# Edge-list windows loaded per group in the first aggregation instead of in the projection phase, and loop branches with a hint

### What is the reference?

```python
x:   (20000, 256) f32;  src, dst: (10000,) int32, sorted by dst
def gat_conv(x, src, dst, W, a_s, a_d, b, heads, ch):
    h = (x @ W).reshape(-1, heads, ch)
    e = leaky_relu(al_s(h)[src] + al_d(h)[dst], 0.2)
    alpha = softmax of e over the edges with the same dst
    return segment_sum(alpha[:, :, None] * h[src], dst) + b
h1 = relu(gat_conv(layernorm(x), ..., W1, heads=4, ch=64))
x  = x + gat_conv(h1, ..., W2, heads=1, ch=256)
z  = layernorm(x);  w = softmax(z @ Wr + br)
for each expert e of 8:
    h = relu(bn(z @ W1[e] + b1[e])); h = relu(bn(h @ W2[e] + b2[e]))
    x += w[:, e] * (h @ Wo[e] + bo[e])
```

### What was edited?

The window loads leave the first phase except for the first three groups' 24, which SyncE issues in its last turns there. The other 17 groups' windows are loaded by SyncE within the first aggregation, three groups ahead, each group after its turn's load of rows; three semaphores count them by slot. GpSimd and VectorE wait for the group's windows, and VectorE computes `place` for one group at a time in place of once for all 160 tiles. The loops of `ring`, of `groups` and of the experts' `supers` are written with an announced back edge (`hint_back_edge=True`); `ring` can leave one turn more to straight code, which SyncE's ring in the aggregation does.

```diff
--- before.py
+++ after.py
@@ -21,9 +21,10 @@
 GROUP = 8
 QUAD = 32
 SUPER = 4
-
-
-def ring(eng, count, front, back, slots=2):
+WINDOWS_AHEAD = 3
+
+
+def ring(eng, count, front, back, slots=2, spare=0):
 
 
 
@@ -32,9 +33,9 @@
     for i in range(slots):
         front(i + 1, (i + 1) % slots, (i + 1) // slots)
         back(i, i, 0)
-    turns = (count - 1) // slots
+    turns = (count - 1) // slots - spare
     if turns > 1:
-        with eng.Fori(1, turns) as k:
+        with eng.bass.Fori(1, turns, engines=[eng.engine], hint_back_edge=True) as k:
             for q in range(slots):
                 front(slots * k + q + 1, (q + 1) % slots, k + (q + 1) // slots)
                 back(slots * k + q, q, k)
@@ -152,6 +153,7 @@
 
         bo3 = sb(top, "bo3", [2 * QUAD + NE, D], F32R)
 
+        window_loaded = [sem(f"window_loaded{b}") for b in range(WINDOWS_AHEAD)]
         with ExitStack() as tables:
             tile_base = sb(tables, "tile_base", [P, NT])
             starts_i = sb(tables, "starts_i", [1, NT], I32)
@@ -168,6 +170,14 @@
 def row_view(table, i, rows=P * SUPER, per=SUPER):
 
     return table[bass.ds(i * P * SUPER, rows), :].rearrange("(p j) d -> p j d", j=per)
+
+
+def fill_window(sp, v, t, b):
+
+
+    first = sp.value_load(v["starts_i"][0:1, bass.ds(t, 1)], min_val=0, max_val=v["E"])
+    sp.dma_start(v["windows"][:, bass.ds(t, 1), :],
+                 v["edge_list"][bass.ds(first, TILE), :].unsqueeze(1)).then_inc(v["window_loaded"][b], 16)
 
 
 def phase_edges_and_layer1(v):
@@ -226,7 +236,7 @@
         const_ready, ends_ready, pairs_ready, list_stored = (S(n) for n in ("const_ready", "ends_ready", "pairs_ready", "list_stored"))
         before_ready, before_used, counted, falls_ready, starts_ready = (
             S(n) for n in ("before_ready", "before_used", "counted", "falls_ready", "starts_ready"))
-        window_loaded = S("window_loaded")
+        window_loaded = v["window_loaded"]
         pe_set, att_ready, dve_set = S("pe_set"), S("att_ready"), S("dve_set")
         x_loaded = [S(f"x_loaded{b}") for b in range(4)]
         h_stored = [S(f"h_stored{b}") for b in range(4)]
@@ -264,19 +274,19 @@
                 else:
                     sp.dma_start(xin[b][:], row_view(x, i)).then_inc(x_loaded[b], 16)
 
-            def fill_windows(i, b, k):
+            def list_and_windows(i, b, k):
                 if isinstance(i, int) and i == 0:
                     sp.wait_ge(pairs_ready, 1)
                     sp.dma_start(edge_list[0:E, :].rearrange("(p c) t -> p c t", c=ECOLS), pairs[:]).then_inc(list_stored, 16)
-                    sp.wait_ge(list_stored, 32)
-                    sp.wait_ge(starts_ready, 1)
-                for j in range(NT // NSUPER):
-                    t = i * (NT // NSUPER) + j
-                    first = sp.value_load(starts_i[0:1, bass.ds(t, 1)], min_val=0, max_val=E)
-                    sp.dma_start(windows[:, bass.ds(t, 1), :],
-                                 edge_list[bass.ds(first, TILE), :].unsqueeze(1)).then_inc(window_loaded, 16)
-            ring(sp, NSUPER, load, fill_windows, 4)
-            sp.wait_ge(window_loaded, 16 * NT)
+                first = last - WINDOWS_AHEAD
+                if isinstance(i, int) and first <= i < last:
+                    if i == first:
+                        sp.wait_ge(list_stored, 32)
+                        sp.wait_ge(starts_ready, 1)
+                    for j in range(GROUP):
+                        fill_window(sp, v, (i - first) * GROUP + j, i - first)
+
+            ring(sp, NSUPER, load, list_and_windows, 4)
             for b in range(4):
                 sp.wait_ge(h_stored[b], 16 * (NSUPER // 4))
 
@@ -716,17 +726,17 @@
                     if u < GROUP and not (isinstance(g, int) and g + 1 >= NG):
                         weigh(g + 1, (b + 1) % SLOTS, k + (b + 1) // SLOTS, u)
                     if u < GROUP and not (isinstance(g, int) and g + 2 >= NG):
-                        select(g + 2, (b + 2) % SLOTS, u)
+                        select(g + 2, (b + 2) % SLOTS, k + (b + 2) // SLOTS, u)
             for u in range(GROUP):
-                select(0, 0, u)
+                select(0, 0, 0, u)
             for u in range(GROUP):
                 weigh(0, 0, 0, u)
-                select(1, 1, u)
+                select(1, 1, 0, u)
             turns = (NG - 2) // SLOTS
             for g in range(SLOTS):
                 body(g, g, 0)
             if turns > 1:
-                with eng.Fori(1, turns) as k:
+                with eng.bass.Fori(1, turns, engines=[eng.engine], hint_back_edge=True) as k:
                     for b in range(SLOTS):
                         body(SLOTS * k + b, b, k)
             for g in range(SLOTS * turns, NG):
@@ -756,7 +766,16 @@
                     sp.wait_ge(agg_ready, (g + 1) * GROUP)
                     sp.dma_start(tile_rows(v["x2_table"], g), res[b][:]).then_inc(res_stored[b], 16)
 
-            ring(sp, NG, load, stores_later(store, NG, SLOTS), SLOTS)
+            store_before = stores_later(store, NG, SLOTS)
+
+            def windows_and_store(g, b, k):
+                if not (isinstance(g, int) and g + WINDOWS_AHEAD >= NG):
+                    sp.wait_ge(v["window_loaded"][b], 16 * GROUP * (k + 1))
+                    for j in range(GROUP):
+                        fill_window(sp, v, (g + WINDOWS_AHEAD) * GROUP + j, b)
+                store_before(g, b, k)
+
+            ring(sp, NG, load, windows_and_store, SLOTS, 1)
             for b in range(SLOTS):
                 sp.wait_ge(res_stored[b], 16 * ((NG - b + SLOTS - 1) // SLOTS))
 
@@ -773,6 +792,7 @@
 
             def gather(g, b, k):
                 wait_count(pool, sums_ready, (g - 2) * GROUP)
+                pool.wait_ge(v["window_loaded"][b], 16 * GROUP * (k + 1))
                 nc.gpsimd.tensor_copy(sources[b][:], windows[:, bass.ds(g * GROUP, GROUP), 0]).then_inc(pool_chain, 1)
                 hold(pool, pool_chain, g + 1, v["waits_passed"])
                 for j in range(GROUP):
@@ -789,7 +809,7 @@
 
         @block.scalar
         def _(act):
-            def select(g, b, u):
+            def select(g, b, k, u):
                 if u == 6:
                     act.wait_ge(selp_ready, g + 1)
                     wait_count(act, ad_ready, g)
@@ -825,16 +845,19 @@
 
             nc.vector.tensor_scalar(bad_far[:], v["bad"][:], float(NOWHERE), None, ALU.mult).then_inc(bad_ready, 1)
             dve.wait_ge(bad_ready, 1)
-            nc.vector.scalar_tensor_tensor(out=place[:], in0=windows[:, :, 1], scalar=bad_far[:, 0:1], in1=v["tile_base"][:],
-                                           op0=ALU.add, op1=ALU.subtract).then_inc(place_ready, 1)
-            dve.wait_ge(place_ready, 2)
+            dve.wait_ge(place_ready, 1)
             chain = Chain(dve, dve_chain, 10)
             chain_t = Chain(dve, tile_chain, 2 if layer == 1 else 1)
             heads = lambda t: t.rearrange("p (h c) -> p h c", h=H)
 
-            def select(g, b, u):
+            def select(g, b, k, u):
                 if u == 5:
                     wait_count(dve, sums_ready, (g - 2) * GROUP)
+                    here = bass.ds(g * GROUP, GROUP)
+                    dve.wait_ge(v["window_loaded"][b], 16 * GROUP * (k + 1))
+                    nc.vector.scalar_tensor_tensor(out=place[:, here], in0=windows[:, here, 1], scalar=bad_far[:, 0:1],
+                                                   in1=v["tile_base"][:, here], op0=ALU.add, op1=ALU.subtract).then_inc(place_ready, 1)
+                    dve.wait_ge(place_ready, g + 2)
                     for j in range(GROUP):
                         ins = nc.vector.tensor_scalar(sel[b][:, j, :], iota_row[:], place[:, bass.ds(g * GROUP + j, 1)], None,
                                                       ALU.is_equal)
```

### What did one profiled run look like?

One profiled execution on the slowest core, in us unless ns is written; L12 is line 12 of the kernel. 1 busy time (PEld: TensorE's weight loads), 2 busy tenths in 40 slices (PEclk: granted clock), 3 DMA queues, 4 the chain that ended last, 5 costly groups with the idle time before them and its releaser, 6 DMA issues.

```text
span 3676.7 us, 61897 instructions
## 1 busy us (share of the span) xinstructions
PE 3447.7 (94%) x19866; PEld 2959.8 (80%) x19866; DVE 2595.2 (71%) x6755; ACT 2189.0 (60%) x3685; POOL 744.7 (20%) x793
## 2 busy tenths in 40 slices
PE   7886888829999999999999999999999999999999
PEld 5665677618888888888888888888888888888888
DVE  6556777737767777777777677767777777777675
ACT  2442444416666666666666666666666666666666
POOL 3434433122111211111121112111211211121110
PEclk9998999959999999999999999999999999999999
DMA  7555555321111100110010011001100110011110
GB/s 198 173 163 148 147 149 149 107 69 41 30 30 42 45 29 29 50 36 29 29 58 29 29 36 51 29 29 40 46 29 29 52 34 29 29 56 30 29 24 13
DMA packets 192165, 220.05 MB, mean 60 GB/s; under 512 B 58140, under 2 KB 166514, under 8 KB 191994
## 3 DMA queue, kind: packets, MB, share of 16 engines
q1 hardware_dynamic: 133194, 125.73, 12.0%
q0 software_dynamic: 28800, 85.56, 7.7%
q10 hardware_dynamic: 30000, 7.07, 0.9%
HBM read 154.97 MB, written 63.32 MB: 59 GB/s over the span
## 4 chain that ended last, share of the span: by engine, by line
PE 67%; ACT 6%; issue 3%; DVE 3%; POOL 0%; DMA 0%; ACTq 0%; DVEq 0%; POOLq 0%
PE e_u L1459 40%; PE e_y L1491 22%; ACT e_h_hi L1215 3%; DVE e_gat L1271 2%; ACT e_msg_hi L1192 1%; ACT e_h L1215 1%; PE e_misc L1408 1%; PE e_misc L1428 1%; PE e_misc L1421 1%; PE e_misc L1448 1%; PE e_misc L1440 0%; PE e_misc L1434 0%; POOL e_gat L1164 0%; DVE e_msg_hi L1267 0%; PE e_misc L1398 0%
## 5 line engine op out<-in xcount | busy, mean ns | idle before, releaser
L1215 ACT ACTIVATE e_h<-e_u,bn_shift,bn_scale 128x512 f32<-128x512 f32 (+1 forms) x1280 | 988.2, 772 | 968.3 <-PE e_u L1459 968.3
L1353 DVE TENSOR_TENSOR e_h_lo<-e_h,e_h_hi 128x512 fp32r<-128x512 f32 (+1 forms) x1280 | 916.7, 729 | 702.9 <-ACT e_h_hi L1215 696.1
L1215 ACT ACTIVATE e_h_hi<-e_u,bn_shift,bn_scale 128x512 fp32r<-128x512 f32 (+1 forms) x1280 | 977.3, 763 | 0.0
L1491 PE MATMUL e_y<-Wo_hi,e_h_hi 128*128 128x256 f32 x2512 | 716.1, 285 | 1.0 <-DVE e_acc L1370 1.0
L1491 PE MATMUL e_y<-Wo_hi,e_h_lo 128*128 128x256 f32 x2512 | 710.0, 283 | 0.0
L1491 PE MATMUL e_y<-Wo_lo,e_h_hi 128*128 128x256 f32 x2512 | 709.9, 283 | 0.0
L1370 DVE SCALAR_TENSOR_TENSOR e_acc<-e_y,e_share,e_acc 128x256 f32<-128x256 f32 x1256 | 526.9, 476 | 51.2 <-PE e_y L1491 50.4
L1155 POOL TENSOR_TENSOR e_rstd<-e_vare,eps_half 128x4 f32<-128x4 f32 x40 | 57.2, 1430 | 2223.4 <-DVE e_vare L1307 2223.4
L1459 PE MATMUL e_u<-e_z_hi,fW_hi 128*128 128x512 f32 (+1 forms) x1280 | 506.1, 395 | 0.1
L1459 PE MATMUL e_u<-e_h_hi,fW_hi 128*128 128x512 f32 (+1 forms) x1280 | 499.1, 390 | 0.0
L1459 PE MATMUL e_u<-e_z_hi,fW_lo 128*128 128x512 f32 (+1 forms) x1280 | 498.6, 390 | 0.0
(11 more groups left out here) (204 smaller groups left out, 4349.9 us busy)
## 6 DMA issues: line engine op xcount, KB each, us to landing
h_table<-hrow POOLq DMA_DIRECT2D x40, 528.0 KB, 3.7
g_own<-h_table SPq DMA_DIRECT2D x20, 1056.0 KB, 10.3
h_table<-g_res SPq DMA_DIRECT2D x20, 1032.0 KB, 7.4
e_own<-h_table SPq DMA_DIRECT2D x40, 516.0 KB, 3.9
xin<-in_x SPq DMA_DIRECT2D x39, 512.0 KB, 3.8
e_xin<-in_x SPq DMA_DIRECT2D x39, 512.0 KB, 4.8
out<-e_acc SPq DMA_DIRECT2D x39, 512.0 KB, 3.2
stage_fW<-in_L_ffn_W ACTq DMA_DIRECT2D x16, 256.0 KB, 6.9
```

The costliest lines, as they stand in the source:

```text
L1215: ins = nc.scalar.activation(o[:, c, 0:w], up[l][:, c, 0:w], ACT.Relu, bias=shift[l][:, e, c:c + 1], scale=scale[l][:, e, c:c + 1])
L1353: nc.vector.tensor_tensor(h_lo[l][e % 2][:, c, 0:w], h[l][:, c, 0:w], h_hi[l][e % 2][:, c, 0:w].bitcast(F32), ALU.subtract).then_inc(lo_re ...
L1491: ins = nc.tensor.matmul(yp[:, j, :], hh[:, c, j * P:(j + 1) * P], ww[:, e, c, :], start=(n == 0), stop=(n == len(terms) - 1))
```

### What were the times without the change?

| | |
|---|---|
| time, median of 3 | 3677.22 us (3677.08 to 3678.36) |
| the profiled execution: time, span | 3678.43 us, 3676.7 us |
| mean granted clock of TensorE | 0.98 |
| busy, share of the span: PE, DVE, ACT, POOL | 94%, 71%, 60%, 20% |
| in the chain of work that ended last: PE, ACT, issue, DVE | 67%, 6%, 3%, 3% |
| window loads | 160 of 1.0 KB, 2.2 us from issue to landing |
| loads of x in the first phase | 39 of 512.0 KB, 3.8 us from issue to landing |

### What was expected?

The prediction took SyncE's issue to pace the first phase, VectorE to be busy in the aggregation and TensorE to bound the experts; -33 - 8 + 4 = -37 us gave 3640 us, range 3626 to 3660.

### Did it help?

The kernel now needs 0.57% less time.

| | before | after |
|---|---|---|
| time, median | 3677.08 us (3668.83 to 3678.36) | 3658.10 us (3654.91 to 3660.85) |
| ratio, 95% interval | | 0.9943 (0.9933 to 0.9954) |
| span of the profiled execution | 3676.7 us | 3654.0 us |
| first operation of the first aggregation | 283.69 us | 258.92 us |
| first operation of the experts' phase | 745.38 us | 721.11 us |

The account below looks back on a forecast made before the run.

Parts of the forecast that it names:

- SyncE's issue time in the first phase: Layer-1 projection: SyncE sets the pace, 6.11 us a turn, four windows 3.7 to 4.5 us of it.
- not 33: Layer-1 projection: about 28 turns left after the early ones, 1.2 us saved in each, so 33 us go.
- turns of 4.9 us in place of 6.11: Layer-1 projection: length of a turn without window loads, taken as 4.9 us.
- the ratio of instruction counts: Layer-1 projection: TensorE's 244 instructions in 50 us early against 189 later, turning 6.11 us into 4.73 us a turn.
- a granted clock of 0.93: Layer-1 projection: the later clock, given as reason for taking 4.9 us a turn.
- The 24 windows at the end add nothing: End of the layer-1 projection: 24 windows, 27 us of SyncE, issued while the last six turns run, add nothing.
- Announced branches give back 8 us: First aggregation: four VectorE gaps put down to issue, 11.4 us, read as loop branches; announced, 8 us come back.
- The cost of the aggregation, 4 us: First aggregation: a small VectorE operation and its wait, about 0.25 us in 20 groups, counted as 4 us added.
- nobody waits there for windows: First aggregation: eight windows cost SyncE about 9 us of a 21.3 us group, buffers three groups ahead, so no wait.
- The rival forecast: First aggregation: window loads stretch each group by 2.2 us, 44 us in all, time 3684 us; slower had chance 0.04.
- nothing for the experts: Experts' phase: branches hidden behind TensorE, so no gain or loss counted.

### Why the forecast had the direction right and the size too large

**The main cause of the measured gain is SyncE's issue time in the first phase, as forecast.** Before, each turn of the first phase issued one load of rows and four window loads on SyncE, one after the other, which took 6.1 us (four windows 3.7 to 5.3 us of it, where the forecast read 3.7 to 4.5), and VectorE waited 69.0 us in all for rows. SyncE itself never waited for a free row buffer there; with the change it does so for 179.5 us. With the windows moved and nothing else changed the kernel took 3654.2 us, ratio 0.9936 (0.9912 to 0.9960), which is the gain of the whole change (0.9943, 0.9933 to 0.9954). That it was SyncE's time for these loads, with the reads of their starts, and not the windows' small pieces in the DMA queues is shown by putting four loads a turn back with an eighth of the pieces: the turn was again 6.17 us and VectorE's wait for rows 68.0 us. A load of rows also took as long to land before (3.9 us between 120 and 200 us) as after (3.8 us).

**The first phase gave 24.8 us, not 33.** This is the term that was mis-sized. The forecast took turns of 4.9 us in place of 6.11, from an early stretch in which TensorE had rows in hand; the ratio of instruction counts behind it (4.73 us) was still further off, and the reason given for the difference, a granted clock of 0.93, did not hold, as it was 1.00 after the change. Measured are 5.1 us, so that the 28 turns give 28 us, of which 3 were lost at the end of the phase. The early stretch, 50 to 100 us, is a mixture, and the trace before shows it on TensorE:

```profile
67.16 1.04 PE L507 MATMUL zTp<-ident,z 128*128 128x128 f32 x8
...
71.72 1.09 PE L507 MATMUL zTp<-ident,z 128*128 128x128 f32 x8
...
77.29 1.09 PE L507 MATMUL zTp<-ident,z 128*128 128x128 f32 x8 [0.92 <-DVE z L464]
...
87.50 1.09 PE L507 MATMUL zTp<-ident,z 128*128 128x128 f32 x8 [0.81 <-DVE z L464]
```

A turn takes 4.56 us there (67.16 to 71.72 us); then GpSimd's subtractions for the experts' weights begin, at 73.56 us, and two turns take 87.50 - 77.29 = 10.2 us, although VectorE waits for no rows between 48 and 87 us. So the pace of the changed kernel stood in the trace before, and the mean hid it. The next limit was a chain that the forecast did not name: GpSimd issues the store of a turn's rows, for which it waits for ScalarE, does a subtraction of 1.28 us, and only then the power for the next normalisation; VectorE waits for that power, and TensorE for VectorE, 1.1 us in every second turn. With the subtractions taken out of the loop four turns took 18.1 us in place of 20.4, so TensorE's own turn is 4.5 us.

**"The 24 windows at the end add nothing" was wrong by 3 us.** The step counted SyncE's 27 us against the six turns still running, but not that the windows were put between the last loads of rows. Those loads went out 10 us apart, VectorE waited 4.8 us for them and TensorE 2.6 us for the last, and its next sixteen matmuls took 5.41 us in place of 3.73. With the 24 windows behind the last load the aggregation began 3.05 us earlier. In that one execution the gain was lost again within the aggregation, as TensorE's granted clock stayed at 0.50 some 9 to 10 us longer; it did so in other runs too, without this move.

**"Announced branches give back 8 us" was wrong: in sum they give nothing.** The forecast took most of four gaps of VectorE in the aggregation, 11.4 us together, for time on the path. Announced, the gaps shrank to 0.9 us, but with the announced loops alone the kernel took 3679.5 us beside 3678.3, ratio 1.0004 (0.9993 to 1.0016). After a gap of 2.92 us VectorE found TensorE's result ready; with a gap of 0.24 us it waited 2.18 us for the same result. A gap cost at most 0.6 us, in the two groups where it can be read without a fall of the clock, and with the announced loops alone the aggregation took 1.6 us less from its first to its eighteenth store. And the announced loop has a price at its end: the experts' phase showed one wait of TensorE put down to issue, which the trace before does not have at that place (waits of the changed kernel, 3340 to 3500 us):

```profile
PE e_u L1482 <- issue: 1.6, 1, 1.6
```

All six kernels with announced loops have this wait, of 1.2 to 1.7 us, and the two with the loops as before have none. The loops are all that differs, so the wait is the announcement's; what takes the time in it is not shown.

The Trainium skill, on its page "Runtime: NRT & Kernel Launch", section "Instruction fetch mechanics", says that a taken branch to a target outside the loaded window forces a fetch by DMA before execution goes on. The trace agrees with the direction: the instruction queue q14 moved 135 packets before and 38 after (137 with the windows moved and the loops as before), and the gap at VectorE's branch fell from 2.9 to 0.24 us.

**The cost of the aggregation, 4 us, was about right.** The operation for one group's `place` takes 0.22 us, and undisturbed groups took 21.1 to 21.6 us in place of 20.9 to 21.4, so 0.2 us a group in 20 groups. That nobody waits there for windows was right as well: SyncE was through with a group's eight 8 us before its next store. The rival forecast, groups stretched by 2.2 us, did not come. That the aggregation as a whole came out only 0.5 us longer in the two profiled executions is in part luck of the clock: between the first and the eighteenth store it fell in six groups before and in four in the changed kernel, each time for some 1.6 us of a group (granted clock 0.92 or 0.93 over the group), and not at all with the windows moved and the loops as before. Two falls fewer save some 3 us and the announced branches 1.6 us, which hides the cost; why the falls are where they are was not tried.

Summed over the two profiled executions: -24.8 in the first phase, +0.5 in the aggregation, +1.6 in the experts, -22.7 us. The forecast had -33, then +4 and -8, and nothing for the experts. The misses add up in one direction, so the median of 3658.10 us came out near the upper end of the stated 3626 to 3660 us.

### What carries over to other kernels?

Where one queue feeds a stage, count what it spends per turn on all that it issues, small loads above all (about 1.1 us each here with the read of a start, at 128 bytes as at 1 KB), and move what is not needed yet to a stage in which that queue has slack, but not in front of the last loads. When a limit is taken away, the new pace is set by the next chain, so look for an in-order engine that has other work standing ahead of the step on the path (here GpSimd's subtraction ahead of the power), before pricing the gain from TensorE's own time. A gap on a busy engine is worth only what is left of it after the wait that follows; look at the next operation that needs another engine.

### What did the hardware show that I had not expected?

- A load of a single entry of 8 bytes took longer to issue on SyncE than one of 128 entries. In the first phase's loop four loads with their reads of starts took 6.6 to 7.4 us with one entry, 3.9 to 5.4 us with sixteen and 4.0 to 5.3 us with 128. In the first four turns, which stand ahead of the loop, it was 4.0 to 4.5 us with one entry, 3.6 to 4.1 us with sixteen and 3.7 to 4.1 us with 128. The Trainium skill, "DMA: Bandwidth & Descriptors", section "Why a DMA increments its semaphore by 16 and not by 1", says that for a load spread over k engines the issuing sequencer itself writes the other 16 - k increments of the semaphore, and that k divides the size of the pattern's outermost dimension above one. For one entry of two integers that makes k at most 2, for sixteen or 128 entries 16. The trace agrees in direction: the queue moved 576 packets more for the 160 loads of one entry and 5120 more for those of sixteen, and a load of one entry took about 0.1 us longer than a window ahead of the loop and 0.5 us longer in it. No run here shows those writes themselves, nor why the difference is larger in the loop.
- TensorE's granted clock was 0.50 (1.2 GHz) at the begin of every first aggregation, behind the idle time between the phases. It rose 26 to 28 us after the begin in four of the traces (before, after, and the two with extra loads) and 36 to 37 us after it in the other four. The first group's store came 48 to 49 us after the begin in the former and 52 to 53 us in the latter, so it is worth 3 to 5 us; what decides it was not tried.
